# Attention in a two-layer fp32 kernel: transposed scores on 64-row tiles behind the probability-value products, and head groups normalised in pairs

## The diff under test

- `scores_t` works on two row tiles of 64 rows: heads 0 and 1 of a group on partitions 0 to 63, heads 2 and 3 on 64 to 127. The two tiles' matmuls are interleaved so that they write different PSUM banks, with one wait of TensorE for a matmul of its own (`st_half`).
- `scores_t` stands directly behind `probs_values`, ahead of `scores_second(..., 2)`; before, it was the slot's last but one piece.
- The heads of two groups are interleaved (`head`), and the value columns of the second group of a pair are offset by 16 columns, so that both groups accumulate in the same PSUM region: `u_copy`, `transpose_u` and `normalise_o` run once per pair of groups.
- The maxima go straight into M2 (two buffers), with -1 in the keys' extra row in place of 1; `negate_maxima` is gone.
- The routing steps of the first chunk are spread over more slots, and start in sequence 5 rather than 7.

```diff
         "compare": 16, "ties": 16, "rank": 18, "reach": 19, "best": 20, "replace": 21, "replace_more": 22,
         "chosen": 23, "masked": 23, "sum": 25, "weights": 26, "turn_weights": 28}
 AHEAD = 5
-EXPLICIT = 7
-FIRST = {"stats": 0, "variance": 1, "rstd": 1, "norm0": 3, "norm1": 4, "turn0": 5, "high0": 5, "low0": 5, "logits0": 7,
-         "exp0": 7, "turn_exp0": 8, "plus0": 8, "turn1": 9, "high1": 9, "invert0": 9, "low1": 9, "logits1": 11,
-         "exp1": 11, "turn_exp1": 12, "plus1": 12, "invert1": 13, "biased": 14, "pairs": 15, "fours": 16, "groups": 17,
-         "compare": 18, "ties": 19, "rank": 20, "reach": 21, "best": 22, "replace": 23, "replace_more": 24,
-         "chosen": 25, "masked": 26, "sum": 27, "weights": 28, "turn_weights": 29}
+EXPLICIT = 5
+FIRST = {"stats": 0, "variance": 2, "rstd": 2, "norm0": 4, "norm1": 5, "turn0": 6, "high0": 6, "low0": 6, "logits0": 8,
+         "exp0": 8, "turn_exp0": 10, "plus0": 10, "invert0": 11, "turn1": 12, "high1": 12, "low1": 12, "logits1": 14,
+         "exp1": 14, "turn_exp1": 16, "plus1": 16, "invert1": 17, "biased": 18, "pairs": 19, "fours": 21, "groups": 22,
+         "compare": 24, "ties": 25, "rank": 26, "reach": 27, "best": 28, "replace": 30, "replace_more": 31,
+         "chosen": 32, "masked": 33, "sum": 35, "weights": 36, "turn_weights": 38}
 SLOTS = 4
...
         Q2 = [YHI[:, 3328 + p * 256:3584 + p * 256] for p in range(2)]
         MTP = PS[:, 1024:1280]
-        M2 = M2T[:, :]
+        M2 = [PRS[:, p * S:(p + 1) * S] for p in range(2)]
         QKF = [ROT[:, p * 512:(p + 1) * 512] for p in range(2)]
         PR = [BUF[:, p * 1536:(p + 1) * 1536] for p in range(2)]
         VPB = [VP[:, p * 1024:(p + 1) * 1024].rearrange("p (t h c) -> p t h c", t=2, c=32) for p in range(2)]
@@ -253,10 +253,17 @@
         CST = [COLS[:, n * B:(n + 1) * B] for n in range(3)]
         XV = X[:, :].rearrange("p (t d) -> p t d", d=D)
 
+        def head(gr, j):
+            return 8 * (gr // 2) + 2 * j + gr % 2
+
+        def value_columns(par, t, h):
+            at = par * 1024 + t * 512 + h * 32 + 16 * (1 - h % 2)
+            return VPS[:, at:at + 32]
+
         def spread_head(gr, j, par):
             return (KQ[gr][32 * j + 8:32 * j + 32, :].bitcast(F32)
                     .rearrange("p (n c) -> p n c", c=256)[:, j:5:4 - j, :],
-                    HL[par][32 * gr + 8 * j:32 * gr + 8 * j + 8, :].bitcast(F32))
+                    HL[par][HD * head(gr, j):HD * head(gr, j) + HD, :].bitcast(F32))
...
@@ -440,10 +447,10 @@
             pool.wait_ge(gu_split, 1)
             g.tensor_tensor(GUS[1], GUS[2], GUS[0], ALU.subtract).then_inc(gu_split, 1)
 
-            g.memset(M2.bitcast(F32), 0.0).then_inc(m_zero, 1)
+            g.memset(PRS[:, :].bitcast(F32), 0.0).then_inc(m_zero, 1)
 
             def clear_values():
-                g.memset(VP[:, :], 0.0).then_inc(v_set, 1)
+                g.memset(VPS[:, :], 0.0).then_inc(v_set, 1)
                 pool.wait_ge(v_set, 1)
                 for p in range(2):
                     g.memset(VPB[p][:, :, :, HD:HD + 1], 1.0).then_inc(v_set, 1)
@@ -453,7 +460,7 @@
                 g.memset(KQ[gr].bitcast(F32), 0.0).then_inc(k_set, 1)
                 pool.wait_ge(k_set, 5 * gr + 1)
                 for j in range(4):
-                    g.memset(KM[gr][32 * j:32 * j + 1, j * 256:(j + 1) * 256].bitcast(F32), 1.0).then_inc(k_set, 1)
+                    g.memset(KM[gr][32 * j:32 * j + 1, j * 256:(j + 1) * 256].bitcast(F32), -1.0).then_inc(k_set, 1)
                 pool.wait_ge(k_set, 5 * (gr + 1))
...
@@ -659,9 +666,8 @@
                                  QKF[par][:, (1 - m) * 256:(2 - m) * 256].unsqueeze(1).broadcast_to([P, 2, 256]),
                                  ACT.Copy).then_inc(qk_hi, 1)
 
-            def u_copy(b, gr):
-                n = b * GROUPS + gr
-                act.wait_ge(pv_mm, n + 1)
+            def u_copy(b, half):
+                act.wait_ge(pv_mm, b * GROUPS + 2 * half + 2)
                 s.activation(US[:, :], PBU, ACT.Copy).then_inc(u_cp, 1)
 
             def o_copy(b):
@@ -670,7 +676,7 @@
 
             def exps(b, gr):
                 n = b * GROUPS + gr
-                act.wait_ge(st_mm, n + 1)
+                act.wait_ge(st_mm, 2 * n + 2)
                 if not begins(b) or gr >= 2:
                     act.wait_ge(pv_mm, n - 1)
                 s.activation(PR[gr % 2], PT[:, :], ACT.Exp, scale=SCALE).then_inc(prob, 1)
@@ -696,10 +702,10 @@
                         act.wait_ge(pv_mm, GROUPS * b + gr - 1)
                         act.wait_ge(g_cwtr, 1)
...
@@ -1020,10 +1025,10 @@
             def shift_rows(b, gr):
 
                 n = b * GROUPS + gr
-                pe.wait_ge(m_neg, n + 1)
+                pe.wait_ge(s_max, 3 * n + 3)
                 for t in range(2):
                     cols = slice(t * 128, (t + 1) * 128)
-                    ins = mm(MTP[:, cols], M2[:, cols], IDR[:, :], start=True, stop=True)
+                    ins = mm(MTP[:, cols], M2[gr % 2][:, cols], IDR[:, :], start=True, stop=True)
                 ins.then_inc(m_tr, 1)
 
             def scores_t(b, gr):
@@ -1033,41 +1038,52 @@
                 if not begins(b) or gr > 0:
                     pe.wait_ge(prob, n)
                 q = Q2[gr % 2]
-                for j in range(4):
-                    mm(PT[:, j * 256:(j + 1) * 256], KM[gr][:, j * 256:j * 256 + 128], q, start=True, stop=True)
-                for j in range(4):
-                    ins = mm(PT[:, 1024 + j * 128:1152 + j * 128], KM[gr][:, j * 256 + 128:j * 256 + 256],
-                             q[:, 128:256], start=True, stop=True)
-                ins.then_inc(st_mm, 1)
+
+                def first_keys(j):
+                    rows = slice(j // 2 * 64, j // 2 * 64 + 64)
+                    return mm(PT[:, j * 256:(j + 1) * 256], KM[gr][rows, j * 256:j * 256 + 128], q[rows, :],
+                              start=True, stop=True, tile_position=(j // 2 * 64, 0))
+
+                def second_keys(j):
+                    rows = slice(j // 2 * 64, j // 2 * 64 + 64)
+                    return mm(PT[:, 1024 + j * 128:1152 + j * 128], KM[gr][rows, j * 256 + 128:j * 256 + 256],
+                              q[rows, 128:256], start=True, stop=True, tile_position=(j // 2 * 64, 0))
+
+                first_keys(0)
+                second_keys(2)
+                second_keys(3).then_inc(st_half, 1)
+                first_keys(1)
+                first_keys(2)
+                pe.wait_ge(st_half, n + 1)
+                second_keys(0)
+                first_keys(3).then_inc(st_mm, 1)
+                second_keys(1).then_inc(st_mm, 1)
 
             def probs_values(b, gr, par):
 
                 n = b * GROUPS + gr
-                if not begins(b) or gr > 0:
-                    pe.wait_ge(o_norm, n)
+                if gr % 2 == 0 and (not begins(b) or gr > 0):
+                    pe.wait_ge(o_norm, 2 * b + gr // 2)
                 pe.wait_ge(masked, 2 * n + 2)
                 for j in range(4):
-                    h = GROUPS * gr + j
-                    dst = PB[32 * j:32 * j + 32, 0:256]
-                    mm(dst, VPB[par][:, 0, h, :], PR[gr % 2][:, j * 256:(j + 1) * 256], start=True, stop=True,
+                    mm(PB[32 * j:32 * j + 32, 0:256], value_columns(par, 0, head(gr, j)),
+                       PR[gr % 2][:, j * 256:(j + 1) * 256], start=gr % 2 == 0, stop=True,
                        tile_position=(0, 32 * j), skip_group_check=True)
                 for j in range(4):
-                    h = GROUPS * gr + j
-                    ins = mm(PB[32 * j:32 * j + 32, 128:256], VPB[par][:, 1, h, :],
+                    ins = mm(PB[32 * j:32 * j + 32, 128:256], value_columns(par, 1, head(gr, j)),
                              PR[gr % 2][:, 1024 + j * 128:1152 + j * 128], start=False, stop=True,
                              tile_position=(0, 32 * j), skip_group_check=True)
                 ins.then_inc(pv_mm, 1)
 
-            def transpose_u(b, gr):
-                n = b * GROUPS + gr
-                pe.wait_ge(u_cp, n + 1)
+            def transpose_u(b, half):
+                pe.wait_ge(u_cp, 2 * b + half + 1)
                 for t in range(2):
                     cols = slice(t * 128, (t + 1) * 128)
                     ins = nc.tensor.transpose(PBU[:, cols], US[:, cols], ident)
                 ins.then_inc(u_tr, 1)
 
             def transpose_o(b, par):
-                pe.wait_ge(o_norm, GROUPS * b + 4)
+                pe.wait_ge(o_norm, 2 * b + 2)
                 for t in range(2):
                     cols = slice(t * 128, (t + 1) * 128)
                     ins = nc.tensor.transpose(o_bank(b)[:, cols], OH[par][:, cols], ident)
@@ -1115,8 +1131,12 @@
                     if gr >= 2 or not first:
                         if gr == 2:
                             pe.wait_ge(v_cp, b + 1)
-                        route_first(b, gr)
+                        if gr % 2 == 0:
```

(100 more changed lines are left out.)

## What the kernel has to compute

```python
def _L1_attn_ref(x, Wq, Wk, Wv, Wo):            # B=16, S=256, E=128, 16 heads of 8
    pos = cosine_positional_encoding(S, DIM_HEAD)
    q = split_heads(x @ Wq) + pos[None, None]
    k = split_heads(x @ Wk) + pos[None, None]
    v = split_heads(x @ Wv)
    scores = jnp.einsum('bhqd,bhkd->bhqk', q, k) * DIM_K ** (-0.5)
    scores = jnp.where(causal_mask[None, None], m_inf, scores)
    attn = jax.nn.softmax(scores, axis=-1)
    out = jnp.einsum('bhqk,bhkd->bhqd', attn, v)
    return out.transpose(0, 2, 1, 3).reshape(B, S, E) @ Wo
...
x = x + _L0_attn_ref(_layernorm(x), ...)
x = x + _L0_ffn_ref(_layernorm(x), ...)          # a gated scan
x = x + _L1_attn_ref(_layernorm(x), Wq, Wk, Wv, Wo)
x = x + _L1_ffn_ref(_layernorm(x), ...)          # 64 experts, 8 chosen per row, and a shared one
```

## The kernel as it stood

| what | value |
|---|---|
| time, median of 3 runs | 933.99 us (933.08 to 935.36) |
| the profiled execution: time, span | 933.3 us, 931.6 us |
| TensorE (PE) busy over the span | 886.2 us (95%) |
| VectorE (DVE) busy | 776.0 us (83%) |
| ScalarE (ACT) busy | 562.6 us (60%) |
| GpSimd (POOL) busy | 570.3 us (61%) |
| 200 to 300 us (attention): PE, DVE, ACT, POOL busy | 97.67, 92.86, 70.99, 56.07 us |
| 200 to 300 us: granted clock | 1.00 |
| the chain that ended last, whole span | PE 83%, DVE 8%, POOL 3% |
| one sequence of the attention, by the chain (231.66 to 248.00 us) | 16.34 us |

### Its profile

How to read it: one execution, slowest core, us unless ns; L and a number is a source line. 1 busy time by engine, 2 the same in 40 slices (tenths; PEclk the granted TensorE clock), 3 DMA queues, 4 the chain that set the end, 5 groups by cost and what they waited for, 6 DMA issues and landing times.

```text
span 931.6 us, 19732 instructions
## 1 busy us (share of the span) xinstructions
PE 886.2 (95%) x5292; PEld 700.0 (75%) x5292; DVE 776.0 (83%) x1753; ACT 562.6 (60%) x941; POOL 570.3 (61%) x672
## 2 busy tenths in 40 slices
PE   3788799999999999999999999999999999999998
PEld 2666577777777776788888888888888888888886
DVE  5886889999899997798698698698698698797664
ACT  0344477776777777655756656656656656656554
POOL 6121685555555667667567567567567567567665
PEclk9999999999999999999999999999999999999999
DMA  9200233333333333334334334434434334435431
GB/s 347 88 0 1 35 51 54 53 48 53 51 46 50 52 52 84 102 119 138 125 119 137 125 117 138 125 118 137 125 119 136 126 118 137 124 118 138 137 128 56
DMA packets 65591, 93.75 MB, mean 101 GB/s; under 512 B 11088, under 2 KB 30672, under 8 KB 65264
## 3 DMA queue, kind: packets, MB, share of 16 engines
q1 hardware_dynamic: 65432, 92.89, 36.2%
q10 hardware_dynamic: 88, 0.10, 0.0%
HBM read 77.15 MB, written 3.15 MB: 86 GB/s over the span
## 4 chain that ended last, share of the span: by engine, by line
PE 83%; DVE 8%; POOL 3%; issue 2%; ACT 2%; DMA 1%; DVEq 0%; ACTq 0%; POOLq 0%
PE PS L852 7%; PE PS L853 7%; PE PS L851 7%; PE PT L851 6%; PE PT L853 6%; PE PT L852 6%; PE PB L1255 6%; PE PB L1256 6%; PE PB L1258 6%; PE PS L1014 4%; PE PB L1052 3%; PE PT L1037 3%; PE PT L1039 2%; DVE MX L1461 2%; PE PB L1066 1%
## 5 line engine op out<-in xcount | busy, mean ns | idle before, releaser
L1790 DVE TENSOR_TENSOR BUF<-PS,CWB 128x512 f32<-128x512 f32 x256 | 174.9, 683 | 74.8 <-ACT PS L784 63.9
L784 ACT ACTIVATE PS<-PS 128x512 f32<-128x512 f32 x256 | 149.1, 582 | 109.0 <-PE PS L853 106.6
L1798 DVE TENSOR_TENSOR BUF<-BUF,PT 128x512 f32<-128x512 f32 x192 | 131.9, 687 | 12.0 <-DVE BUF L1790 2.9
L1461 DVE TENSOR_REDUCE MX<-PS 128x2 f32<-128x512 f32 (+1 forms) x192 | 128.1, 683 | 9.7 <-PE PS L1016 5.9
L557 POOL TENSOR_TENSOR PRX<-BUF,PRX 128x512 fp32r<-128x512 f32 x64 | 82.9, 1296 | 56.7 <-ACT PRX L794 56.4
L557 POOL TENSOR_TENSOR WL<-BUF,WH 128x512 fp32r<-128x512 f32 x64 | 82.9, 1295 | 50.7 <-ACT WH L794 50.6
L557 POOL TENSOR_TENSOR PRY<-BUF,PRY 128x512 fp32r<-128x512 f32 x64 | 83.0, 1297 | 50.0 <-ACT PRY L794 50.0
L676 ACT ACTIVATE BUF<-PT 128x1536 f32<-128x1536 f32 x64 | 92.9, 1451 | 22.4 <-PE PT L1039 22.0
L852 PE MATMUL PS<-YLO,GUH 128*128 (+1 forms) x264 | 103.7, 393 | 0.0
L853 PE MATMUL PS<-YHI,GUL 128*128 (+1 forms) x264 | 103.6, 393 | 0.0
L851 PE MATMUL PS<-YHI,GUH 128*128 (+1 forms) x264 | 103.4, 392 | 0.0
(11 more groups left out here) (374 smaller groups left out, 2261.5 us busy)
## 6 DMA issues: line engine op xcount, KB each, us to landing
CWB<-CWD SPq DMA_DIRECT2D x512, 128.0 KB, 2.8
YLO<-YHI SPq DMA_DIRECT2D x96, 48.0 KB
YLO<-HL SPq DMA_DIRECT2D x94, 48.0 KB
GUW<-gu SPq DMA_DIRECT2D x1, 4224.0 KB, 16.1
WD<-wd SPq DMA_DIRECT2D x1, 2112.0 KB, 22.1
X<-x SPq DMA_DIRECT2D x4, 512.0 KB, 5.9
out<-X SPq DMA_DIRECT2D x8, 256.0 KB, 3.3
YHI<-HL SPq DMA_DIRECT2D x32, 48.0 KB
```

What stands on the lines that cost most here:

```text
L784: s.activation(EG[u % 3], EG[u % 3], ACT.Silu).then_inc(e_silu, 1)
L1461: v.tensor_reduce(MX[:, col:col + 512 // k], PS[:, bank * 512:(bank + 1) * 512].rearrange("p (j k) -> p j k", k=k), AX.X, ALU.max).then_in ...
L1790: v.tensor_tensor(SIL[u % 2], EG[u % 3], CW[u % SLOTS], ALU.mult).then_inc(e_act, 1)
L1798: v.tensor_tensor(PRF[u % 4], SIL[u % 2], EU[u % 3], ALU.mult).then_inc(e_prod, 1)
```

## On the chip

Change in run time: +0.84%.

The changed kernel takes 943.04 us (median of 4 runs, 942.08 to 943.74), against 934.25 us for the kernel before in the same comparison: the ratio is 1.0084, with a 95% interval of 1.0066 to 1.0102. It is 8.8 us slower, where 16 us less had been forecast.

What follows compares the result with a forecast made beforehand. TensorE was taken to set the attention's pace, VectorE close behind. -0.38, +0.19 and -0.12 gave -0.31 us per group, 20 us over 64 groups; a new stall left 16 us. Predicted: 918 us, range 904 to 932 us.

Steps and rivals of the forecast that it cites:

- a gain of 0.31 us a group on TensorE: Attention, TensorE: -0.38 transposed scores, +0.19 change of tiling, -0.12 transposes; 0.31 us less per group, 20 us over 64 groups.
- a new stall: Attention, turn of the maxima: waits for the later third maximum, eating about a quarter of the gain, leaving 0.25 us per group.
- Half of the transposes go: Attention, TensorE: half of the transposes of 0.24 us per group disappear, -0.12 us.
- Weight loads of the row tiles overlap: Transposed scores, TensorE: loads of different row tiles overlap, so 0.88 us per group becomes 0.50 us, -0.38.
- A change of tiling costs 0.19 us: Attention, TensorE: row tiles behind the value products add one change of tiling per group, +0.19 us.
- VectorE must follow: Attention, VectorE: loses 0.4 to 0.5 us of work per group (negation, half the normalising), so it allows TensorE's new pace.
- The strongest way to the other side: Transposed scores: loads don't overlap, eight take about 0.8 us; with tiling change and stall about 938 us; slower overall given 0.13.
- The expert stage is unchanged: Expert stage, after the attention: claimed unchanged by the edit; no time was given to it in the sum.
- the forecast net gain of the tiling: Transposed scores, per group: -0.38 us from overlapping row tiles, set against +0.19 us for the extra change of tiling.

## Review

### Why the prediction was wrong

The forecast was 918 us, from a gain of 0.31 us a group on TensorE of which a quarter would be lost in a new stall. Measured were 943.04 us against 934.25. Two terms of its sum were mis-sized: the transposed scores, whose wait inside was priced at nothing, and the stall. Two losses stood in no term: the start of the attention and the expert stage.

**The main cause of the slower kernel is the place of the transposed scores, directly behind the products of probabilities and values.** With the transposed scores on 128 rows, the kernel with all the rest of the change took 944.64 us at the new place and 929.25 us at the old one, a difference of 15.4 us from the place alone. No run has the row tiles at the old place; that the place costs them as much is argued from the turn of the maxima, which takes the same at the new place with row tiles (17.3 us over 48 groups) and without (17.2 us). The place costs in two ways.

1. *In every slot*, 10.9 us over the 48 groups from the fourth sequence to the last (the steady part below). The matmuls of the second scores (`scores_second`, whose maxima VectorE takes last) now come after the transposed scores, so VectorE's third maximum ends later, and between them and the next turn of the maxima TensorE has little else to do. At the new place the turn of the maxima took 17.2 us over these groups, at the old place 8.4 us, and q and k, which stand behind it once a sequence, 10.9 against 9.0 us. The transposed scores on 128 rows pay a change of tiling too (53.5 against 42.4 us), of which the second scores then save 8.5 us (36.9 against 45.4 us).
2. *At the start*. In the first sequence there are no value products ahead, and the second group's transposed scores waited for ScalarE's exponentials while TensorE had nothing else (an activation table load of 1.28 us stands ahead of these exponentials, in the kernel before too). It stood idle from 115.2 to 116.2 us and again for 1.8 us, from 117.1 to 118.9 us (before: 1.2 and 0.6 us), and the granted clock was at 0.5 from 117.3 to 130.9 us. From the sum of q and k for the second sequence to that for the third it took 21.21 us in place of 14.78 us. With the old order in the first sequence alone the stretch of lower clock was gone and the kernel took 938.56 us, 4.5 us less. All three traces with the new order at the start have a second stretch of lower clock after 117 us (6.8, 6.8 and 13.6 us long); the five that begin in the old order, the kernel before among them, have none.

Point by point:

- *Half of the transposes go, -0.12 us a group.* Right: 11.7 us fell to 5.6 us over 48 groups, -0.127 us a group. Pairs of groups, maxima in place and spread routing steps did pay by themselves: with the transposed scores in their old form and place the steady part took 184.1 us in place of 191.4 us, and the kernel 929.25 us (ratio 0.9945, 0.9926 to 0.9964).
- *Weight loads of the row tiles overlap, and the transposed scores with their change of tiling take 0.50 + 0.19 us.* This term failed. They took 0.86 us in the chain, the change of tiling included, 0.02 us less than on 128 rows before. Without TensorE's wait for its own matmul (in a kernel that writes two heads' scores for the second half of the keys over part of those for the first half) they took 0.65 us, close to the 0.69 us of the forecast. So the overlap and the change of tiling were sized well, and the wait, which stood in the diff in plain sight, was priced at nothing. It costs 0.19 us a group, 9.3 us over 48 groups; without it the kernel took 932.95 us, 10.1 us less. The wait is there because both row tiles write the last PSUM bank. The Trainium skill, in "TensorEngine Tiling (Array Packing)", section "Restrictions and Gotchas", says that different row tiles cannot access the same PSUM bank simultaneously and that software must synchronise them; the runs here show only what the synchronising costs.
- *A change of tiling costs 0.19 us.* Right, and paid once more. The matmul behind the row tiles took 0.43 us, as the one behind the column tiles had, against 0.24 us elsewhere. The Trainium skill, in "TensorEngine Tiling (Array Packing)", section "Key Properties", says that changing the tiling mode drains TensorE; by that rule the trace agrees, with 0.43 against 0.24 us.
- *A new stall behind the third maximum eats a quarter of the gain, 0.06 us a group.* The mechanism was right, the size was not: the turn of the maxima took 7.8 us more over 48 groups, 0.16 us a group, and q and k behind it 1.8 us more, together 0.20 us a group. With the own wait in place, these two took back what the transposes (6.1 us) and the second scores (3.1 us) had given: the steady part measured 191.4 us before and 192.9 us after.
- *VectorE must follow, and does.* Right: from 200 to 300 us it was busy for 82.93 us in place of 92.86 us, and that bought no time by itself.
- *The strongest way to the other side was that the weight loads don't overlap, with 938 us.* The direction was the one that came, but by luck, not for that reason: the loads overlap, since the piece fell to 0.65 us once the wait was gone.
- *The expert stage is unchanged.* Missed. The new value buffer has 16 columns more, so the buffers behind it lie 64 bytes further on, and a round of the expert stage took 70.15 us in place of 69.69 us. With that move alone in the kernel before, a round took 70.13 to 70.15 us and the kernel 936.27 us beside 932.93 us, one run of each.
- *The start was not looked at.* The sum was taken per group from the steady part and multiplied by 64. The sum of q and k for the fourth sequence came 6.8 us late, at 150.4 us in place of 143.6, and that stood in none of its terms.

In sum, from the kernel before to the changed one in the profiled executions, 10.2 us, each part rounded: 6.8 us ahead of the fourth sequence's sum, 1.5 us in the steady part (7.2 us of gain from pairs, maxima in place and routing, 2.1 us from the row tiles, 10.9 us of loss from the place), and 2.0 us behind it, where each round of the expert stage takes 0.46 us more. The kernel before had itself 3.4 us at the lower clock at 380 us, which the changed one doesn't have, and its first round took 71.35 us against 70.18 us.

What stays open is why the moved buffers slow the expert stage's matmuls. The loss is spread in steps of a few ns over many of them, and no single wait shows it. That the new order at the start brings the second stretch of lower clock is shown by putting the order back. That it does so through the idle time is read from the traces: the second idle time was 1.8 us long in all three that show the second stretch, and 0.6 us in the five that don't. No run changed the idle time alone. How long TensorE stays at the lower clock also differs from run to run by itself: in three of 15 further runs of the kernel before the mean granted clock was 0.987 to 0.988 and the time 935.5 to 937.6 us, in the other twelve 0.990 to 0.994 and 932.7 to 935.1 us.

### What to carry to other kernels

When a piece moves up in a software-pipelined slot, ask what is pushed behind it and who waits for that: here 0.9 us of matmuls put ahead of the ones that feed the next reduction turned a hidden reduction into a wait in each slot. Price a wait of an engine for its own result like an instruction (0.19 us a group here, as much as the forecast net gain of the tiling), and work out the first slot by itself, where the work that should fill the wait doesn't exist yet. A buffer that grows by a few bytes moves all those behind it, so compare the stages that the change doesn't touch too, round by round.

### What the runs showed of the hardware

- Two row tiles of 64 rows do work at the same time: four matmuls of 256 columns and four of 128 took 0.65 us, the entry into the new tiling included, against 1.06 us on 128 rows at the same place. Each change of tiling cost about 0.19 us (the first matmul behind it took 0.43 us against 0.24 us).
- A wait of TensorE for its own matmul, placed two matmuls later, cost 0.19 us a group (the piece took 0.86 us with it and 0.65 us without).
- A shift of buffers by 64 bytes, in a stage whose instructions did not change, made each round of 69.69 us longer by 0.44 to 0.46 us. The matmuls of the expert stage whose own operands had not moved took longer on average too: 396 ns against 389 ns for the first product into the gate's banks (450 to 900 us).
- The granted clock fell to 0.5 around TensorE's second idle time at the start of the attention (1.8 us long; in three runs the fall came from just after its beginning to 0.6 us after its end), and in the changed kernel it stayed there until 130.9 us, although TensorE had been busy from 118.9 us on, with no idle time above 0.05 us.
- ScalarE's first exponentials of the attention had an activation table load of 1.28 us directly ahead of them, in every trace.
